# A graph-attention layer on one core: its preparation moved to plain fp32, with each engine's queue written out by hand

### What is the reference?

```python
# x: (4096, 256); adj: (4096, 4096) int32, 0 or 1; W1: (256, 256); b1, a1, a2: (256,); b2: scalar
def reference(x, adj, W1, b1, a1, a2, b2):
    h = jnp.maximum(_layernorm(x, axis=-1), 0.0)
    h = h @ W1 + b1
    e = jax.nn.leaky_relu((h @ a1)[:, None] + (h @ a2)[None, :] + b2, 0.2)
    attention = jax.nn.softmax(jnp.where(adj > 0, e, -1e12), axis=1)
    return x + jax.nn.elu(attention @ h)
```

### What does the change do?

- hnT and W1x stay plain fp32: hnT_lo, W_hi and W_lo are gone, and a projection is one fp32 product for each half of the 256 features in place of three fp32r products.
- W1 times a1 and a2 is made on TensorE from a transposed W1 and vectors turned into columns, in place of VectorE's reductions; b1 comes into all partitions by a product with ones. The broadcast load of the vectors is gone.
- Mean and variance come from 32 bn_aggr on VectorE in place of seven GpSimd operations per group.
- The queues of TensorE, VectorE and ScalarE are written out group by group, in half groups; xn has four buffers in place of two, and the transposes alternate between two pairs of banks. ScalarE normalises two tiles of groups 0 to 3 and three of groups 4 to 7.
- R is made from a transposed row [tiles, 128], its exponential, a store to a DRAM buffer and a broadcast load, once for the first 8 tiles and once for the other 24.
- Masks (0,0,0) and (0,0,1) and three signs stand before the main loop; the last group's extra columns go straight from PSUM to s2 and cr, so that the maximum does not wait for h_raw, and the loop begins with the high part of the first tile. hp_lo of the first tile follows.
- 12 products of ones stand ahead of TensorE's first work and between its first steps.

```diff
 ROUNDS = PAIRS // SLOTS
 GT = 4
 GROUPS = TILES // GT
-NORM_ACT = 2
+NORM_ACT = (2, 2, 2, 2, 3, 3, 3, 3)
+WARM = (6, 3, 3)
...
-        xn = over("xn", [P, 2, GT, F], fp32, w_hi, 2 * 2 * CW * 4)
-        hnT = over("hnT", [P, 2, KC, GT * P], fp32r, w_hi, 3 * 2 * CW * 4)
-        hnT_lo = over("hnT_lo", [P, 2, KC, GT * P], fp32r, w_hi, 2 * CW * 4)
...
+        xn = over("xn", [P, XN, GT, F], fp32, w_hi, 2 * CW * 4)
+        hnT = over("hnT", [P, 2, KC, GT * P], fp32, w_hi, 3 * 2 * CW * 4)
+        W1T = over("W1T", [P, KC, F], fp32, y)
         hsrep = over("hsrep", [P, KC, P], fp32, o_s)
...
-            for g in range(GROUPS):
+            sp.dma_start(x_s[:, 0:GT // 2, :], x_v[:, 0:GT // 2, :]).then_inc(x_first, 16)
+            sp.dma_start(x_s[:, GT // 2:GT, :], x_v[:, GT // 2:GT, :]).then_inc(x_in[0], 16)
+            for g in range(1, GROUPS):
                 load_nodes(g)
-                if g == 3:
+                if g == 5:
                     load_adj(0, 0)
             for s in range(1, SLOTS):
                 load_adj(s, s)
...
+            def spread(k):
+
+                a, b = R_PART[k]
+                tiles = slice(a, b)
+                sp.wait_ge(r_ready, k + 1)
+                sp.dma_start(r_rows[tiles, :], r_row[k][:, :]).then_inc(r_out, 16)
+                sp.wait_ge(r_out, (k + 1) * 16)
+                sp.dma_start(R[:, a * P:b * P],
+                             r_rows[tiles, :].rearrange("t p -> (t p)").partition_broadcast(P)).then_inc(R_in, 16)
+
+            spread(0)
...
+                        if first and (r, s) == (0, 1):
+                            spread(1)
...
-            def moments(g):
-
-                pool.wait_ge(stat_ready, g + 1)
-                st, mo = stats[:, g, :, :], mom[:, g, :, :]
-                pool.tensor_tensor(mo[:, 0, :], st[:, :, 1], st[:, :, 4], ALU.add)
-                pool.tensor_tensor(mo[:, 1, :], st[:, :, 1], st[:, :, 4], ALU.subtract)
-                link(pool.tensor_tensor(mo[:, 2, :], st[:, :, 2], st[:, :, 5], ALU.add))
-                pool.tensor_scalar(mean[:, g * GT:(g + 1) * GT], mo[:, 0, :], 0.5, None, ALU.mult)
...
+            act.dma_start(v_rows[:, :], vectors[0:3 * F].rearrange("(r p) -> r p", p=P)).then_inc(rows_in, 16)
...
             act.dma_start(W1x[:, :, 0:F], W1.rearrange("(c p) f -> p c f", p=P)).then_inc(w_in, 16)
-            act.dma_start(vec[:, :], vectors.partition_broadcast(P)).then_inc(vec_in, 16)
...
+            def keep_WT():
+
+                act.wait_ge(WT_ps, 1)
+                act.activation(W1T[:, :, :], ps[:, 2:2 + KC, 0:F], ACT.Copy).then_inc(WT_kept, 1)
...
+            def keep_wv():
+
+                act.wait_ge(wv_ps, 1)
+                act.activation(W1x[:, :, F:HW], ps[:, 4, WV:WV + 2 * KC].rearrange("p (c a) -> p c a", c=KC), ACT.Copy)\
+                    .then_inc(w1x_ready, 1)
+                act.activation(ba[:, :], ps[:, 4, BA:BA + 2], ACT.Copy).then_inc(ba_kept, 1)
...
             def root(g):
 
-                act.wait_ge(var_ready, g + 1)
-                act.activation(std[:, g * GT:(g + 1) * GT], var[:, g * GT:(g + 1) * GT], ACT.Sqrt,
-                               scale=0.25, bias=eps[:, 0:1]).then_inc(std_ready, 1)
+                act.wait_ge(agg_ready, GT * (g + 1))
+                act.activation(std[:, g * GT:(g + 1) * GT], agg[:, g, :, 1], ACT.Sqrt, bias=eps[:, 0:1]).then_inc(std_ready, 1)
...
+            def exp_r(k):
+
+                act.wait_ge(r_copied, k + 1)
+                act.activation(r_row[k][:, :], r_row[k][:, :], ACT.Exp).then_inc(r_ready, 1)
...
+            act.wait_ge(pool_c, 1)
+            keep_acol()
+            repeat_b1()
             act.wait_ge(eps_ready, 1)
             root(0)
             normalise(0)
+            keep_WT()
+            relu_T(0, (0,))
             root(1)
+            relu_T(0, (1,))
+            keep_wv()
+            root(2)
             normalise(1)
...
+            normalise(5)
+            relu_T(4)
+            normalise(6)
+            root(7)
+            relu_T(5, (0,))
+            exp_r(0)
+            relu_T(5, (1,))
+            relu_T(6, (0,))
+            sign(0, 0, 1)
+            act.wait_ge(c_ready, EARLY // GT)
+            act.activation(p[:, 0:EARLY], cp[:, 0:EARLY], ACT.Exp).then_inc(p_ready, 1)
+            relu_T(6, (1,))
+            normalise(7)
+            relu_T(7)
+            sign(0, 0, 2)
+            high(0, 0, 0)
             act.wait_ge(g_ready, 1)
...
+                    if begin and c == 1:
+                        exp_r(1)
...
+                    if begin and c == 1:
+                        scale_h(*ahead(ic, r, c, 2)[1:])
+                        act.wait_ge(c_ready, GROUPS)
+                        act.activation(p[:, EARLY:TILES], cp[:, EARLY:TILES], ACT.Exp).then_inc(p_ready, 1)
...
+            def weigh():
+
+                pe.wait_ge(acol_kept, 4)
+                pe.wait_ge(WT_kept, 1)
+                for kc in range(KC):
+                    for c in range(KC):
+                        pe.matmul(ps[:, 4, WV + 2 * kc:WV + 2 * kc + 2], W1T[:, c, kc * P:(kc + 1) * P], acol[:, A2:A1S + 1, c],
+                                  start=c == 0, stop=c == KC - 1)
+                for c in range(KC):
+                    pe.matmul(ps[:, 4, BA:BA + 2], b1rep[:, c, :], acol[:, A1:A2 + 1, c], start=c == 0, stop=False)
+                pe.matmul(ps[:, 4, BA:BA + 1], ones[0:1, 0:P], v_row[0:1, 3 * F:3 * F + 1], start=False, stop=True)\
+                    .then_inc(wv_ps, 1)
...
-            def project(g, u):
-
-                pe.wait_ge(hn_lo_ready, g * KC + KC)
-                for t in range(GT):
-                    if at_least(g, 1) and t % (GT // 2) == 0:
-                        pe.wait_ge(h_kept, 2 * g - 1 + t // (GT // 2))
+            def project(g, hf):
+
+                pe.wait_ge(hn_ready, g * KC + KC)
+                if g >= 1:
+                    pe.wait_ge(h_kept, 2 * g - 1 + hf)
+                for t in (2 * hf, 2 * hf + 1):
                     acc, node = ps[:, H0 + t, 0:HW], slice(t * P, (t + 1) * P)
                     for kc in range(KC):
-                        pe.matmul(acc, hnT[:, u, kc, node], W_hi[:, kc, :], start=kc == 0, stop=False)
-                        pe.matmul(acc, hnT[:, u, kc, node], W_lo[:, kc, :], start=False, stop=False)
-                        last = pe.matmul(acc, hnT_lo[:, u, kc, node], W_hi[:, kc, :], start=False, stop=kc == KC - 1)
...
+            def turn_r(k):
+
+                a, b = R_PART[k]
+                pe.transpose(ps[0:b - a, RB[k], 0:P], cr[:, a:b], ident[:, :]).then_inc(rT_ready, 1)
+
+            def sum_h():
+
+                pe.wait_ge(hsrep_ready, 1)
+                for kc in range(KC):
+                    last = pe.matmul(ps[:, 0, 0:F], hsrep[:, kc, :], W1x[:, kc, 0:F], start=kc == 0, stop=kc == KC - 1)
...
+            turn_vectors()
+            spread_b1()
+            keep_warm(WARM[1])
+            turn_W1()
+            keep_warm(WARM[2])
+            transposes(0)
+            weigh()
+            pe.wait_ge(w1x_ready, 1)
             project(0, 0)
-            transposes(2, 0)
+            transposes(1)
+            pe.wait_ge(ba_kept, 1)
+            pe.wait_ge(b1_kept, 1)
+            project(0, 1)
+            transposes(2, (0,))
+            project(1, 0)
...
+            project(4, 1)
+            transposes(6, (0,))
...
+            pe.wait_ge(r_copied, 1)
+            transposes(6, (1,))
+            project(5, 1)
+            project(6, 0)
+            transposes(7)
+            project(6, 1)
+            project(7, 0)
+            project(7, 1)
+            sum_h()
...
+            pe.wait_ge(cr_end, 1)
+            turn_r(1)
             pe.wait_ge(g1_ready, 1)
-            pe.matmul(ps[:, H0, 0:1], ones[0:1, 0:P], gm[0:1, 1:2], start=True, stop=True).then_inc(g_ps, 1)
-            spread(GROUPS - 1, 1)
+            pe.matmul(ps[:, GB, 0:1], ones[0:1, 0:P], gm[0:1, 1:2], start=True, stop=True).then_inc(g_ps, 1)
...
+            def first_tile():
+
+                pe.wait_ge(hi_ready, 1)
+                pe.wait_ge(hp_tile, 1)
+                pe.wait_ge(hsum_kept, 1)
+                for ib in range(BANKS):
+                    if ib == H0:
+                        pe.wait_ge(h_kept, 2 * GROUPS - 1)
+                    if ib == H0 + 2:
+                        pe.wait_ge(h_kept, 2 * GROUPS)
+                    if ib == RB[1]:
+                        pe.wait_ge(r_copied, 2)
+                    pe.matmul(ps[:, ib, 0:HW], w_hi[:, 0, 0, ib * P:(ib + 1) * P], hp_hi[:, 0, :], start=True, stop=False)
+                pe.wait_ge(hp_first, 1)
+                for ib in range(BANKS):
+                    pe.matmul(ps[:, ib, 0:HW], w_hi[:, 0, 0, ib * P:(ib + 1) * P], hp_lo[:, 0, :], start=False, stop=False)
...
-            def statistics(g):
-
-                dve.wait_ge(x_in[g], 16)
-                for t in range(GT):
+            def statistics(g, hf):
+
+                if hf == 0:
```

(161 more changed lines are left out.)

304 lines of the change are left out of this document (116 added, 188 removed).

### What did one profiled run look like?

One profiled execution on the slowest core, in us unless ns is written; L12 is line 12 of the kernel. 1 busy time (PEld: TensorE's weight loads), 2 busy tenths in 40 slices (PEclk: granted clock), 3 DMA queues, 4 the chain that ended last, 5 costly groups with the idle time before them and its releaser, 6 DMA issues.

```text
span 433.6 us, 8603 instructions
## 1 busy us (share of the span) xinstructions
PE 411.1 (95%) x3375; PEld 408.0 (94%) x3375; DVE 384.1 (89%) x405; ACT 316.8 (73%) x312; POOL 35.7 (8%) x97
## 2 busy tenths in 40 slices
PE   0789989999999999999999999999999999999995
PEld 0688979999999999999999999999999999999995
DVE  3999889999999579999999299999994799999944
ACT  2678899999997388958765788967664879586522
POOL 2334200000000030000000300000000300000003
PEclk9999989999999999999999999999999999999999
DMA  8940015466555706655557436548388066566302
GB/s 271 385 182 1 0 38 203 168 214 210 213 210 205 289 5 232 251 195 193 243 184 266 182 112 254 215 132 303 110 317 295 14 241 236 195 212 243 126 5 93
DMA packets 22360, 80.68 MB, mean 186 GB/s; under 512 B 1472, under 2 KB 14016, under 8 KB 14144
## 3 DMA queue, kind: packets, MB, share of 16 engines
q1 hardware_dynamic: 21920, 79.70, 52.1%
q10 hardware_dynamic: 416, 0.66, 0.5%
HBM read 76.15 MB, written 4.19 MB: 185 GB/s over the span
## 4 chain that ended last, share of the span: by engine, by line
PE 88%; DVE 7%; ACT 2%; DMA 2%; issue 0%; POOL 0%; SPq 0%; ACTq 0%; DVEq 0%
PE ps L615 51%; PE ps L617 26%; PE ps L637 2%; PE ps L638 2%; PE ps L639 2%; DVE stats L677 2%; DMA x_s<-x 2%; DVE hnT_lo L704 1%; PE ps L543 1%; DVE h_raw L713 1%; PE ps L545 1%; PE ps L544 1%; DVE xn L694 1%; PE ps L531 1%; ACT h_raw L451 1%; DVE adj_s L751 1%
## 5 line engine op out<-in xcount | busy, mean ns | idle before, releaser
L615 PE MATMUL ps<-hp_hi,w_hi 128*128 (+1 forms) x944 | 230.1, 283 | 1.6 <-DVE hp_lo L881 1.0
L617 PE MATMUL ps<-hp_lo,w_hi 128*128 (+1 forms) x944 | 229.8, 283 | 0.0
L751 DVE SCALAR_TENSOR_TENSOR adj_s<-R,p,adj_s 128x1024 f32<-128x1024 f32 x128 | 165.0, 1329 | 24.5 <-ACT adj_s L395 24.4
L615 PEld LDWEIGHTS ps<-hp_hi,w_hi 128*128 128x128 f32 x944 | 179.3, 190 | 2.0 <-issue 1.2
L617 PEld LDWEIGHTS ps<-hp_lo,w_hi 128*128 128x128 f32 x944 | 179.2, 190 | 0.0
L403 ACT ACTIVATE w_hi<-adj_s 128x2048 fp32r<-128x2048 f32 x64 | 122.4, 1913 | 39.4 <-DVE adj_s L751 39.2
L761 DVE SCALAR_TENSOR_TENSOR w_lo<-adj_s,w_hi 128x2048 fp32r<-128x2048 f32 x64 | 145.9, 2280 | 0.1
L395 ACT ACTIVATE adj_s<-adj_s 128x2048 f32<-128x2048 int32 x64 | 122.3, 1911 | 20.3 <-DMA adj_s<-adj_t 20.0
L615 PE MATMUL ps<-hp_hi,w_lo 128*128 (+1 forms) x944 | 123.0, 283 | 0.0
L615 PEld LDWEIGHTS ps<-hp_hi,w_lo 128*128 128x128 f32 x944 | 117.3, 189 | 0.0
L331 POOL TENSOR_TENSOR y<-y,h_sum 128x2064 f32<-128x2064 f32 x3 | 12.8, 4256 | 273.0 <-ACT y L467 273.0
(11 more groups left out here) (92 smaller groups left out, 265.6 us busy)
## 6 DMA issues: line engine op xcount, KB each, us to landing
adj_s<-adj_t SPq DMA_DIRECT2D x64, 1024.0 KB, 4.8
x_s<-x SPq DMA_DIRECT2D x8, 512.0 KB, 10.5
o_s<-x SPq DMA_DIRECT2D x3, 1024.0 KB, 7.6
out<-o_s SPq DMA_DIRECT2D x6, 512.0 KB, 6.9
adj_s<-x SPq DMA_DIRECT2D x1, 1024.0 KB, 5.5
out<-adj_s SPq DMA_DIRECT2D x8, 128.0 KB, 1.7
vec<-vectors ACTq DMA_DIRECT2D x1, 384.5 KB, 6.4
W1x<-W ACTq DMA_DIRECT2D x1, 256.0 KB, 4.3
```

What stands on the lines that cost most here:

```text
L615: last = pe.matmul(acc, block_w, hh, start=fresh, stop=False)
L617: pe.matmul(acc, block_w, hl, start=False, stop=False)
L751: last = dve.scalar_tensor_tensor(sgn, R[:, ds(ic * CW, CW)], p[:, ds(source(r, c) + s, 1)], sgn, ALU.max, ALU.mult)
```

### How long did it take before?

| | |
|---|---|
| time, median of 3 runs (range) | 435.43 us (435.4 to 436.04) |
| the profiled execution: its time, its span | 435.46 us, 433.6 us |
| TensorE (PE) busy | 411.1 us, 95% |
| VectorE (DVE) busy | 384.1 us, 89% |
| ScalarE (ACT) busy | 316.8 us, 73% |
| first product of the main loop starts | 57.66 us |
| projections, L543, L544, L545: 64 each, mean of one | 303, 291, 291 ns |
| transposes of xn, L531: 64 | 10.2 us |
| transposes for R, L555: 32 | 4.9 us |
| mean granted TensorE clock, 56 to 62 us; 62 to 400 us | 0.72; 1.00 |

### Faster or slower?

Faster: a run takes 1.6% less time than it did.

The changed kernel took 428.12 us (median of 4 runs, 427.52 to 430.41) against 435.41 us (4 runs, 435.39 to 436.04): ratio 0.9839, 95% interval 0.9814 to 0.9865. The profiled execution took 427.52 us with a span of 425.7 us, 7.9 us less than before.

What follows compares the result with a forecast made beforehand. The prediction took TensorE to bound the main loop and VectorE's late-fed queue the work before it. An earlier loop start and a closed hole gave 435.4 - 5.2 - 0.6 = 429.6 us, range 426.5 to 432.5.

Steps and rivals of the forecast that it cites:

- Main loop bound by TensorE, worth what moves its start: Main loop: TensorE is busy without a break, so the gain is its start moving 5.2 us earlier from 57.66 us, plus start repairs.
- Until then VectorE's queue is the limit, and hnT_lo's 10.3 us leave it: Before the main loop: VectorE's queue, fed late and busy almost without pause to 44 us, limits; the change removes hnT_lo's 10.3 us.
- 64 fp32 products at 0.43 us for 192 at 0.12 us; without R's transposes a group takes 4.3 us: TensorE's projections: 27.5 us against 23 us, offset by dropping R's 32 transposes (3.5 us); a group takes 4.3 us.
- First projection near 12.7 us, eight groups end near 47.5, I take 49: Projections before the loop: start near 12.7 us, end near 47.5; with a mask and some waits 49, against 52.75 before.
- From the last projection to the loop in 3.5 us instead of 4.9: Between projections and loop: only the maximum, its exponential and one scaled tile are needed, about 3.5 us against 4.9.
- 32 bn_aggr cost 3 to 5 us: VectorE's statistics before the loop: 32 added bn_aggr, estimated at 3 to 5 us from 0.16 us tiny operations.
- The clock probably falls again: Around the main loop's start: the clock, 0.72 there before the change, probably falls again.
- The other side: Projections wait for VectorE's full queue: groups of 6.1 us, loop start about 65 us, time about 442 us; slower: 0.04.

### Why was the prediction right, and which of its steps were off?

**The main cause.** The kernel is 7.3 us faster (428.12 us for 435.41) because TensorE's projections begin at 11.95 us in place of 17.00 and then follow one another almost without a wait, so that the main loop, bound by TensorE, begins at 50.45 us in place of 57.66. The largest part of the early beginning comes from VectorE's queue: group 0 is inverted and normalised before the statistics that wait for group 1's data. With only that order undone the changed kernel took 432.42 us in place of 428.12, and the loop began at 57.77 us. Of this delay of 7.3 us, 3.4 stayed and 3.9 went with TensorE's pace, which was half for its work from 12 to about 23 us, after idle times of 1.1 us (for W1's load) and 1.7 us (for group 0): with 14 more products of ones, which kept TensorE busy, the same late order began its loop at 53.86 us and took 430.82 us. These starts are of one profiled execution each, and that of the late order alone is its slowest run (433.32 us; its fastest took 430.15). The Trainium skill, "TensorE: Matmul & The Clock Gate", section "What's actually happening", says that the array's clock is throttled by default and that activity releases it. The pace in the second of these runs agrees; the granted clock reads 1.00 in both, and without any products of ones TensorE idled 1.0 and 2.4 us between its first steps, and still projected at full pace from 11.86 us. So that filling the gaps helped is shown, and which gap costs how much is open.

The order is not all of the 5.05 us by which the first projection is earlier. With the late order and the gaps filled it began at 15.36 us, against 17.00 before. In the kernel before, VectorE also made the columns of W1 and the split weights first, and the transposes of group 1, queued ahead of the first projection, waited 2.12 us for hnT_lo. These were not tested alone in the new order; in the old one, without hnT_lo and the split weights, the first projection began at 16.54 us.

The changed kernel with one part undone at a time gives: that order 4.3 us, as many transposes more on TensorE as R needed before (32) 2.5 us, the old end of the preparation 0.9 us. Each is a difference of medians of kernels whose own runs spread by 1.3 to 3.2 us; the 95% intervals of the first two kernels are clear of the changed kernel's, that of the third is not. That they add up to 7.7 us, near the whole, is no proof, since the first holds a part that goes with TensorE's pace.

**"Main loop bound by TensorE, worth what moves its start": right.** The earlier start (7.21 us) and the closed wait (0.57 us) make 7.78 of the 7.9 us of span.

**"Until then VectorE's queue is the limit, and hnT_lo's 10.3 us leave it": right only up to the first projection.** From there on TensorE in the kernel before waited 1.6 us in all up to the last projection (0.95 us for normalised tiles, 0.6 us for VectorE's additions into h_raw), so the two engines were nearly level. Freeing VectorE was no gain by itself: the kernel before with plain fp32 alone took 435.76 us, as before (ratio 1.0007, 0.9997 to 1.0016); TensorE's group was then 4.8 us long, and VectorE waited 10.6 us for it. The gain from the first projection to the last was 0.59 us in all. In the new queues, which were balanced for it, plain fp32 is needed: with the three fp32r products put back the kernel took 442.65 us. The two aren't additive.

**"64 fp32 products at 0.43 us for 192 at 0.12 us; without R's transposes a group takes 4.3 us": right.** Eight products lasted 3.49 us (22.73 to 26.22 us in the chain of waits), 0.436 each, and a group 4.37 us. The Trainium skill, "FP8 and Floating Point Precision", section "TensorE Precision Notes", gives true fp32 as four passes; here one product cost 0.436 / 0.12 = 3.6 fp32r products, somewhat less than four. That R's move off TensorE counts was shown by adding 32 transposes: 430.62 us, the loop 2.8 us later.

**"First projection near 12.7 us, eight groups end near 47.5, I take 49": mis-sized by 1.9 us.** They began at 11.95 and ended at 47.11 us. The 1.5 us that were put in for masks and waits did not occur: both masks ran on VectorE while TensorE projected. The prediction named 12.7 us without saying what brings it; that was the largest term (5.05 us), and the order at the head of VectorE's queue should have been named. That it came so near to 11.95 is, as far as its text shows, luck and not a reading of the mechanism.

**"From the last projection to the loop in 3.5 us instead of 4.9": right in size (3.34 us), in part for another reason.** It credited the shorter dependence, the maximum without h_raw. With that alone undone (429.05 us) the stretch was 3.74 us, so it is worth 0.4 us. The rest: before, the first mask ended at 53.3 us, after the last projection (52.75), with h_raw's additions behind it; after, the second ended at 46.9 us, under the last projections. And the first product no longer waits for hp_lo, the low part of the first scaled tile, which before began at 57.02 us, 0.64 us ahead of the first product. These two are read from VectorE's timelines and weren't tested alone. Before:

```profile
50.83 2.48 DVE L751 SCALAR_TENSOR_TENSOR adj_s<-R,p,adj_s 128x1024 f32<-128x1024 f32 x2
53.22 1.29 DVE L713 TENSOR_TENSOR h_raw<-ps,b1x 128x516 f32<-128x516 f32 x2
...
57.02 0.89 DVE L881 SCALAR_TENSOR_TENSOR hp_lo<-h_raw,u,hp_hi 128x258 fp32r<-128x258 f32 x2 [0.99 <-ACT hp_hi L445]
```

After:

```profile
44.44 2.49 DVE L846 SCALAR_TENSOR_TENSOR adj_s<-R,p,adj_s 128x1024 f32<-128x1024 f32 x2
```

**"32 bn_aggr cost 3 to 5 us": 3.0 us. "The clock probably falls again": it did,** 0.57 from 50 to 54 us. The 16 products of the first tile took 3.5 us (50.45 us to the next start at 53.97); in the kernel with the old loads, where the granted clock stayed at 1.00, the first eight took 1.04 us in place of 1.83. The clock's fall is likely a source of the spread of the changed kernel's runs (427.5 to 430.4 us), which wasn't tested.

**The other side (each group waiting on one set of four banks, about 442 us)** did not come: no projection of the changed kernel waited for the banks. With hnT_lo and the three products back in the new order the loop did begin at 64.56 us and the kernel took 442.65 us, near the forecast's 65 and 442. But the projections waited 5.0 us for hnT_lo and only 2.9 us for the additions that free the banks, so the nearness of the number is in part chance.

Two more parts of the change brought no time. Without the 12 products of ones the kernel took 428.30 us, no difference. With the old first loads it took 426.85 us, 1.3 us less than the changed kernel, although its first projection was 0.85 us and its loop 1.0 us later; its first 16 products of the loop took 2.0 us in place of 3.5, at a granted clock of 1.00 in place of 0.57.

### What carries over to other kernels?

Look first at the head of each in-order queue: an operation that waits for later data, set before one that could feed the bottleneck, delays everything behind it about one for one when the bottleneck has no slack (3.4 us of the loop's start for 3.8 us of the first transposes, with TensorE kept busy), and more where TensorE's pace falls with it. Relieving an engine pays only up to the next engine's load: sum each engine per group before and after, and take the larger. Move side work such as masks to where its engine waits anyway.

### What did the runs show that was not expected?

- At the start TensorE ran at half pace in stretches whose granted clock reads 1.00: in the kernel with the old VectorE order the rows 16 to 24 us give 1.00, but four projections took 3.6 us instead of 1.75. Durations and spacings have to be looked at beside the clock column.
- Beside a mask GpSimd's small operations got four to six times as long. GpSimd's timeline of the changed kernel; the masks ran from 40.08 and from 44.44 us:

```profile
32.17 0.31 POOL L335 TENSOR_SCALAR cr<-h_raw,gm 128x4 f32<-128x4 f32 x1 [1.50 <-DVE h_raw L831]
32.42 0.19 POOL L336 COPY s<-h_raw 128x4 f32<-128x4 f32 x1
...
44.62 1.27 POOL L335 TENSOR_SCALAR cr<-h_raw,gm 128x4 f32<-128x4 f32 x1 [1.81 <-DVE h_raw L831]
45.84 1.13 POOL L336 COPY s<-h_raw 128x4 f32<-128x4 f32 x1
```

  The Trainium skill, "SBUF — State Buffer", section "Who interferes with whom", says that a VectorE instruction with two SBUF inputs contends with a GpSimd instruction that reads SBUF; the mask is such an instruction, and the trace agrees. VectorE then waited 0.34 us for GpSimd, close to the loop's start.
- Group 0's data was not what mainly held up the kernel before: VectorE's first statistics began at 5.3 us there, at 3.6 us in the changed kernel, and at 4.23 us in the changed kernel with the old loads, whose loop began 1.0 us later and whose time was no longer for it.
- An earlier start of the loop is not yet the same amount of time. TensorE's clock at that point gave or took 1.5 us between kernels (16 products in 2.0 or 3.5 us), and single profiled executions of kernels whose runs spread by up to 3.2 us should be read with that in mind.
